# Where x is normalised: one GpSimd pass, or one ScalarE activation in front of the context's split

**Profile.** One profiled execution on the slowest core, in us unless ns is written; L12 is line 12 of the kernel. 1 busy time (PEld: TensorE's weight loads), 2 busy tenths in 40 slices (PEclk: granted clock), 3 DMA queues, 4 the chain that ended last, 5 costly groups with the idle time before them and its releaser, 6 DMA issues.

```text
span 282.0 us, 8775 instructions
## 1 busy us (share of the span) xinstructions
PE 256.4 (91%) x3300; PEld 205.6 (73%) x3300; DVE 207.0 (73%) x423; ACT 179.3 (64%) x365; POOL 201.5 (71%) x234
## 2 busy tenths in 40 slices
PE   7746929999999999999999999999999999997682
PEld 7644827787878787878878787888787878784550
DVE  2145475778897878787879797979888888687643
ACT  1536783959585867767685858585859495847210
POOL 8167635988879696969696969696978879646630
PEclk9979986999999999999999999999999999999979
DMA  7998003535464738191928272726464554210103
GB/s 241 316 295 84 3 0 80 146 77 153 126 177 116 185 98 205 76 224 77 221 81 188 106 168 95 197 78 186 117 180 120 153 151 114 40 78 0 74 16 135
DMA packets 42361, 36.51 MB, mean 129 GB/s; under 512 B 33608, under 2 KB 35656, under 8 KB 42320
## 3 DMA queue, kind: packets, MB, share of 16 engines
q1 hardware_dynamic: 42320, 35.95, 48.2%
HBM read 19.69 MB, written 8.39 MB: 100 GB/s over the span
## 4 chain that ended last, share of the span: by engine, by line
POOL 46%; issue 35%; PE 7%; DVE 3%; DMA 3%; ACT 2%; SPq 2%; POOLq 0%; DVEq 0%
POOL p_lo L326 22%; POOL c_lo L319 11%; POOL y_sb L333 5%; DMA x_sb<-in_x_dram 3%; POOL ln L299 3%; DVE b_lo L516 2%; SPq L237 1%; POOL ln L296 1%; POOL ln L297 1%; POOL xn L301 1%; POOL ln L310 1%; ACT b_hi L668 1%; POOL ar L351 1%; PE S L933 1%; PE S L898 1%
## 5 line engine op out<-in xcount | busy, mean ns | idle before, releaser
L326 POOL TENSOR_TENSOR p_lo<-prob,p_hi 128x512 f16<-128x512 f32 x64 | 73.5, 1160 | 9.0 <-ACT prob L614 9.0
L333 POOL TENSOR_TENSOR y_sb<-x_sb,o_sb 128x512 f32<-128x512 f32 x32 | 40.4, 1283 | 39.6 <-DVE o_sb L453 39.6
L435 DVE TENSOR_REDUCE nmax<-D 128x8 f32<-128x1024 f32 x32 | 39.1, 1220 | 5.5 <-PE D L807 5.3
L608 ACT ACTIVATE p_hi<-D 128x512 f16<-128x512 f32 x64 | 38.5, 602 | 7.0 <-PE D L849 7.0
L614 ACT ACTIVATE prob<-D 128x512 f32<-128x512 f32 x64 | 39.4, 615 | 0.0
L898 PE MATMUL S<-ar,yT 128*128 128x136 f32 x256 | 37.6, 291 | 0.0
L319 POOL TENSOR_TENSOR c_lo<-c_sb,c_hi 128x1024 f16<-128x1024 f32 x15 | 31.9, 2129 | 3.6 <-ACT c_hi L556 3.6
L898 PEld LDWEIGHTS S<-ar,yT 128*128 128x128 f32 x256 | 31.9, 190 | 3.3 <-issue 0.3
L756 PEld LDWEIGHTS M<-xT,wq 128*128 128x128 f32 x256 | 31.0, 192 | 3.1 <-issue 1.0
L410 DVE TENSOR_TENSOR g_lo<-T,g_hi 128x512 f16<-128x512 f32 x32 | 22.2, 693 | 14.3 <-ACT g_hi L587 14.3
L756 PE MATMUL M<-xT,wq 128*128 128x128 f32 x256 | 31.2, 275 | 0.8 <-ACT xT L562 0.8
(11 more groups left out here) (123 smaller groups left out, 735.4 us busy)
## 6 DMA issues: line engine op xcount, KB each, us to landing
x_sb<-in_x_dram SPq DMA_DIRECT2D x16, 512.0 KB, 4.1
c_sb<-in_ctx_dram SPq DMA_DIRECT2D x16, 512.0 KB, 4.8
out_dram<-o_out SPq DMA_DIRECT2D x15, 512.0 KB, 2.7
wq<-in_L_xattn_Wq_d_dram SPq DMA_DIRECT2D x1, 512.0 KB, 6.6
wqk_f<-in_L_xattn_W_qk_dram SPq DMA_DIRECT2D x1, 512.0 KB, 8.7
wv_f<-in_L_xattn_Wv_u_dram SPq DMA_DIRECT2D x2, 256.0 KB, 9.1
a_f<-in_L_ffn_A_dram SPq DMA_DIRECT2D x1, 512.0 KB
b_f<-in_L_ffn_Bw_dram SPq DMA_DIRECT2D x1, 512.0 KB, 11.8
```

Of the source, the lines that this page charges most:

```text
L326: nc.gpsimd.tensor_tensor(p_lo[:, g, :], prob[:, g, :], p_hi[:, g, :], ALU.subtract).then_inc(plo_ready4, 1)
L333: nc.gpsimd.tensor_tensor(y_sb[:, b % RING, half(k)], x_sb[:, b % RING, half(k)], o_sb[:, b % 2, half(k)], ALU.add).then_inc(y_ready2, 1)
L435: nc.vector.tensor_reduce(nmax[:, :, G4 * j:G4 * j + G4], D[:].rearrange("p z (h t) -> p z h t", t=P), AX.X, ALU.max, negate=True).then_in ...
L608: nc.scalar.activation(p_hi[:, g, :], D[:, g % 2, :], ACT.Exp, scale=SOFT).then_inc(exp_ready8, 1)
```

**Timings so far.**

- time, median of 3 runs: 284.11 us
- profiled execution: its own time, its span: 283.76 us, 282.0 us
- mean granted TensorE clock: 0.976 of full speed
- TensorE busy: 256.4 us, 91%
- VectorE busy: 207.0 us, 73%
- GpSimd busy: 201.5 us, 71%
- ScalarE busy: 179.3 us, 64%

**Task.**

```python
def _layernorm(x, axis=-1, eps=1e-05):
    m = jnp.mean(x, axis=axis, keepdims=True)
    v = jnp.var(x, axis=axis, keepdims=True)
    return (x - m) / jnp.sqrt(v + eps)
...
    def _L0_xattn_ref(Q, K, Wq_d, W_qk, Wkv_d, Wv_u):
...
        C_q = Q @ Wq_d
        C_kv = K @ Wkv_d
        CqWqk = (C_q @ W_qk).reshape(b, n, H, LKV)
        scores = jnp.einsum('bnhl,bkl->bhnk', CqWqk, C_kv) / jnp.sqrt(jnp.asarray(LKV, dtype=Q.dtype))
        attn = jax.nn.softmax(scores, axis=-1)
        V_up = (C_kv @ Wv_u).reshape(b, nkv, H, HD)
        out = jnp.einsum('bhnk,bkhd->bnhd', attn, V_up)
        return out.reshape(b, n, H * HD)
...
    x = x + _L0_xattn_ref(_layernorm(x, axis=-1), ctx_4096, L0_xattn_Wq_d, L0_xattn_W_qk, L0_xattn_Wkv_d, L0_xattn_Wv_u)
    x = x + _L0_ffn_ref(_layernorm(x, axis=-1), L0_ffn_route_w, L0_ffn_A, L0_ffn_Bw)
```

**Patch.** The full-size pass over x leaves GpSimd. GpSimd keeps the statistics of one value per row, and adds one: `ln[:, 0, 3:4]`, minus the mean times the scale. ScalarE computes `xn` in one activation, Identity of scale times x plus bias, between the second `g_hi` and `c_hi` (in iteration 0 behind the copies of the first context, in iteration 1 in front of the experts' weights). The wait for the free buffer of `xn` goes with it.

```diff
-        ln = sb("ln", [P, 2, 3], f32)
+        ln = sb("ln", [P, 2, 4], f32)
...
-            def normal_x(b):
+            def scale_x(b):
                 if not live(b):
                     return
                 pool.wait_ge(x_stat, b + 1)
                 wait(pool, xn_ready, b)
-                wait(pool, xT_mm2, 2 * (b - 1))
                 part, stat = ln[:, 0, :], mv[:, 0, b % 2, :]
                 nc.gpsimd.tensor_scalar(part[:, 1:2], stat[:, 1:2], 1.0, EPS, ALU.mult, ALU.add).then_inc(x_ln, 1)
                 nc.gpsimd.tensor_scalar(part[:, 0:1], stat[:, 0:1], -1.0, 0.0, ALU.mult, ALU.add).then_inc(x_ln, 1)
                 pool.wait_ge(x_ln, 3 * b + 1)
                 nc.gpsimd.tensor_tensor(part[:, 2:3], part[:, 1:2], powers[:, 0:1], ALU.pow).then_inc(x_ln, 1)
                 pool.wait_ge(x_ln, 3 * b + 3)
-                nc.gpsimd.tensor_scalar(xn[:, b % 2, :], x_sb[:, b % RING, :], part[:, 0:1], part[:, 2:3],
-                                        ALU.add, ALU.mult).then_inc(xn_ready, 1)
+                nc.gpsimd.tensor_tensor(part[:, 3:4], part[:, 0:1], part[:, 2:3], ALU.mult).then_inc(x_scale, 1)
...
-                normal_x(i)
+                scale_x(i)
                 p_low(i - 2, 2)
...
+            def normal_x(b):
+                if live(b):
+                    act.wait_ge(x_scale, b + 1)
+                    wait(act, xT_mm2, 2 * (b - 1))
+                    nc.scalar.activation(xn[:, b % 2, :], x_sb[:, b % RING, :], ACT.Identity, bias=ln[:, 0, 3:4],
+                                         scale=ln[:, 0, 2:3]).then_inc(xn_ready, 1)
+
...
                 g_high(i - 1, 1)
                 if i == 0:
                     first_context_high()
+                normal_x(i)
+                if i == 0:
                     context_weights()
                 if i != 1:
                     c_high(i)
```

More of the change, by code:

```diff
@@ L143, in xattn_ffn_kernel @@
         c0_mm2, c0hi_ready2, c0lo_ready2 = sem("c0_mm2"), sem("c0hi_ready2"), sem("c0lo_ready2")
-        x_bn2, x_stat, x_ln, xn_ready = sem("x_bn2"), sem("x_stat"), sem("x_ln"), sem("xn_ready")
+        x_bn2, x_stat, x_ln, x_scale, xn_ready = (sem(n) for n in ("x_bn2", "x_stat", "x_ln", "x_scale", "xn_ready"))
         xT_mm2, xT_ready2 = sem("xT_mm2"), sem("xT_ready2")
```

**Effect.** Slower: a run takes 3.5% more time than it did.

The changed kernel takes 294.81 us (median of 3 runs, 292.18 to 297.31) against 284.11 us. The ratio is 1.0348, with an interval of 1.0269 to 1.0428: 3.5% slower. The profiled execution took 294.81 us, its span is 292.9 us, 10.9 us longer than before. The experiments further down are compared with the kernel before timed again beside them (medians 286.01 and 284.72 us). A median is over all executions, while a ratio and its interval leave out slow ones, those over 1.5% above the fastest of the same kernel, so a ratio isn't the quotient of the two medians beside it.

What follows compares the result with a forecast made beforehand. The prediction took TensorE to bound the kernel from about 60 us on; 14 blocks times 0.45 us of stall, about +6 us, on 284.1 gave 290.0 us, range 286.0 to 293.0.

Steps and rivals of the forecast that it cites:

- TensorE bounds the steady part, and relieving GpSimd gives nothing: From about 60 us on: TensorE busy 15.00 of 15 us, so taking the 1.20 us pass off GpSimd mostly lengthens its wait.
- The chain of waits in the kernel before put 46% of the span on GpSimd: Steady part, other side: GpSimd sets the pace, 14 blocks lose up to 1.20 us, about 267 us; faster by over 1%: 0.07.
- The stall is 0.45 us, as xn costs what c_hi costs, 1.05 us: Blocks 2 to 15: xn behind the second g_hi ends at 148.05, TensorE stands 0.45 us each, about +6 us.
- c_hi comes 1 us later, and GpSimd's wait absorbs that: In each block: c_hi and GpSimd's c_lo come about 1 us later, absorbed by GpSimd's wait of 2.4 us behind c_lo.
- The first two blocks cancel and the last have no xn: Both ends: earlier GpSimd and later ScalarE about cancel in the first two blocks; the last blocks have no xn.

**Why the prediction was right in its direction and wrong in its size.**

It forecast 290.0 us (286.0 to 293.0), slower; 294.81 us were measured, 3.5% slower, so the direction and the main mechanism hold, and the time lies above the range. Two of its steps failed: it priced the moved activation at 1.05 us, and it took a later `c_hi` to cost nothing, as it followed it to GpSimd only. Below, a block is the time from the first step of one block's keys on ScalarE, `k_f`, to that of the next.

**Main cause.** `xn` comes too late for TensorE. GpSimd had it ready two microseconds before TensorE wanted it. As an activation behind the second `g_hi` on ScalarE, it ends only at 152.20 us in one block, and TensorE, whose matmuls filled 15.00 of 15 us before, waits for it: its weight loads stand idle 0.56 us. The block takes 15.35 us where it took 14.77, which makes 7.5 of the 10.9 us that the span grew. With the activation another place later, behind `c_hi`, the weight loads stood 1.50 us and the block took 16.30 us; with it one place earlier and x loaded earlier, both this wait and that for x vanished, the block took 14.77 us again and the kernel 0.9948 times the kernel before (0.9903 to 0.9994), with the same work on ScalarE.

**"TensorE bounds the steady part, and relieving GpSimd gives nothing": right.** With the full pass left out altogether the block stayed at 14.77 us, and GpSimd's wait for VectorE's output grew from 2.40 to 2.99 us. In the change itself that wait hardly moved (29.3 us in 12 times, from 28.1); the time taken off GpSimd went into a new wait for `c_hi`. The chain of waits in the kernel before put 46% of the span on GpSimd, and that was misleading: it followed one path through GpSimd's work, while the full window of TensorE showed which engine had no room.

**"The stall is 0.45 us, as xn costs what c_hi costs, 1.05 us": too small, a failed step.** The place was right: the activation starts 2.87 us behind `k_f`, where `c_hi` started at 2.86. The term was mis-sized: the activation took 1.23 us, not 1.05. The stall was 0.56 us by the wait and 0.58 by the length of the block, so 13 blocks gave 7.5 us instead of 5.9 (the sum counted 14, for about 6). `c_hi` was the nearest row but has no operand per row; `xn` reads a scale and a bias from memory. An activation with two such operands that nobody read, put into the kernel before, took 1.23 us too. Both differ from `c_hi` also in writing f32 and not f16, but between the copies out of TensorE's tile `T` this made no difference, 0.60 us for either. The Trainium skill, "ScalarE: Activation LUTs", section "What ACT_TABLE_LOAD costs", gives about 93 ns for each operand of one value per row, so an estimate of 0.19 us for two; the rows differ by 0.18 us and agree.

**"c_hi comes 1 us later, and GpSimd's wait absorbs that": the other failed step.** It followed `c_hi` to GpSimd only. `c_hi` came 1.1 us later and GpSimd absorbed it at no cost, mostly by the time that the pass had left: `c_lo` started only 0.54 us later. But the queue that issues the DMAs waits for `c_hi` too, to transpose it, and the load of the next x stands behind it in that queue. So x landed later, VectorE's statistics waited for it (7.8 us in 11 times, from 0.8 in 3), the work behind them on VectorE was late, and two of 13 blocks were longer by this, the longer one by 0.82 us: 1.06 us. VectorE has room for a wait of about 0.74 us in a block, and what goes beyond is paid: waits of 0.98 and 1.57 us cost 0.24 and 0.82. The small sum hides how large this cost is, since the longer block made VectorE reach its statistics 0.58 us later too. With `c_hi` delayed by an activation that nobody reads and `xn` left on GpSimd, the load of x was issued as late (6.36 us behind `k_f`, 6.35 in the changed kernel) but the blocks were short: VectorE waited 12.8 us, 13 blocks took 4.12 us more than before, and the kernel 1.0176 times as long. With `xn` on ScalarE one place earlier and nothing else, VectorE waited for x up to 2.13 us, and the kernel was still 1.0149 times the one before. The Trainium skill, "DMA: Bandwidth & Descriptors", section "Anatomy of one DMA — SWDGE (gpsimd) path", says that a DMA's semaphore wait takes place on the issuing sequencer before dispatch, and that the DMA engines themselves wait on none. That section follows a DMA issued by GpSimd; here SyncE issues them, and the traces agree for it: its queue waited 48.0 us in 12 times for `c_hi` ahead of the transpose (36.5 in 13 in the kernel before), the load of x was issued 1.28 us behind that, and 3.4 us ahead of it once the two were swapped.

**"The first two blocks cancel and the last have no xn": not shown for either end.** Up to the third block the profiled execution took 0.49 us longer; but over eight profiles, of the kernel before, the changed one and six variants, the third block's keys started at 54.4 to 56.8 us, so 0.49 us says nothing. From the last block's keys to the end it took 1.82 us longer. The first 20 us of this tail are the same in all eight, to 0.02 us in the busy time of each engine. The rest follows TensorE's mean granted clock: 13.8 to 14.5 us at 0.88 of full speed (the kernel before among them), 15.0 to 15.6 at 0.78, 16.3 to 16.4 at 0.69 (the changed kernel among them). The kernel with the longest stalls for `xn` had the shortest tail, 33.8 us from the last block's keys against 36.3 in the changed one. What decides the clock there, and whether the change has a share in it, isn't shown.

The sum as measured in the profiled spans: 7.5 us of stalls for `xn`, 1.1 us of late x, 0.5 us at the start, 1.8 us in the tail, 10.9 us together; the prediction had about 6, all of it for the first term. The first two alone would give 284.1 + 8.6 = 292.7 us, just inside the range, and the interval of the ratio holds it (284.1 times 1.0269 is 291.8). So the two failed steps brought the time to the edge of the range, and what took it beyond are the two ends, which differ between executions for reasons that stay open.

**What to carry to other kernels.**

When an operation moves to another engine, the question is when its result comes, not how much work each engine has: find its slot in the new engine's order, what releases the instruction in front of it, and when the reader that has no slack wants it. Then do the same for everything behind the slot, the queue that issues the DMAs included, since a transfer that waits for a late tile holds back every transfer behind it. Price an activation with scale and bias per row from a row that has such operands; where the kernel has none, a plain copy is a lower bound. And where an engine has a little room, here VectorE with 0.74 us in a block, a growing delay costs nothing at first and everything beyond that.

**What the runs showed of the hardware beyond that.**

An activation of 128x1024 with a scale and a bias per row took 1.23 us, and a copy of the same size without them, written in f16, 1.05 us. The same normalisation as one GpSimd pass took 1.20 us. GpSimd's product of two values per row took 0.19 us. Activations in a row overlapped: `c_hi` started at 152.10 us, and `xn` ahead of it ended at 152.20.
